# Two chunks per weighting operation in the second pass of a graph attention layer

### What is the reference?

```python
h_src = h[src]                                     # (E, 8, 32)
...
ex = jnp.exp(alpha - amax[dst])                    # (E, 8)
denom = jax.ops.segment_sum(ex, dst, num_segments=n)
attn = ex / jnp.maximum(denom[dst], 1e-10)
out = jax.ops.segment_sum(h_src * attn[..., None], dst, num_segments=n)
return out.reshape(n, H * D) + bias
```

### What was edited?

One weighting now covers two neighbouring chunks: it waits for the rows of both and for the ring slots of both, and signals once. The matmuls and the loads count these signals by pairs. The loop of VectorE weights at even steps alone, and adds one chunk at each step as before.

```diff
         def sums_sync():
             for c in range(NCD):
                 if c >= RB:
-                    sp.wait_ge(msgs_v.s, msgs_v.n(c - RB + 1))
+                    sp.wait_ge(msgs_v.s, msgs_v.n((c - RB) // 2 + 1))
                 sp.dma_start(hs[:, c % RB, :], rows_spill[c]).then_inc(spill.s(c, RB), 16)
 
-        def weighted_rows(eng, c):
-            eng.wait_ge(exps.s, exps.n(c // 4 + 1))
-            eng.wait_ge(spill.s(c, RB), spill.n(c, RB))
+        def weighted_rows(c):
+
+            v.wait_ge(exps.s, exps.n(c // 4 + 1))
+            v.wait_ge(spill.s(c, RB), spill.n(c, RB))
+            v.wait_ge(spill.s(c + 1, RB), spill.n(c + 1, RB))
             if c >= 8:
-                eng.wait_ge(summed.s, summed.n(c - 7))
-            return eng.tensor_tensor(msg[:, c % 8, 0:D].rearrange("p (h d) -> p h d", h=H),
-                                     hs[:, c % RB, :].rearrange("p (h d) -> p h d", h=H),
-                                     lanes(msg[:, c % 8, D:TW], H, HD), ALU.mult)
+                v.wait_ge(summed.s, summed.n(c - 6))
+            two_msgs, r0 = msg[:, c % 8:c % 8 + 2, :], c % RB
+            return v.tensor_tensor(two_msgs[:, :, 0:D].rearrange("p c (h d) -> p c h d", h=H),
+                                   hs[:, r0:r0 + 2, :].rearrange("p c (h d) -> p c h d", h=H),
+                                   two_msgs[:, :, D:TW].rearrange("p c (h o) -> p c h o", o=1)
+                                   .to_broadcast([P, 2, H, HD]), ALU.mult)
...
-                pe.wait_ge(msgs_v.s, msgs_v.n(c + 1))
+                pe.wait_ge(msgs_v.s, msgs_v.n(c // 2 + 1))
...
-                if c < NCD:
-                    weighted_rows(v, c).then_inc(msgs_v.s, 1)
+                if c < NCD and c % 2 == 0:
+                    weighted_rows(c).then_inc(msgs_v.s, 1)
                 c = n - 4
```

### Where does the old version spend its time?

The page is one execution under the profiler, slowest core; times in us unless marked ns, Lnnn a source line. Parts: engine busy times, 40 slices in busy tenths (PEclk is TensorE's granted clock), DMA queues, the critical chain, the costliest instruction groups (busy, mean ns, idle before and its releaser), DMA issues. The chain is left out here.

```text
span 10901.8 us, 118569 instructions
## 1 busy us (share of the span) xinstructions
PE 6748.0 (62%) x28359; PEld 3900.7 (36%) x28359; DVE 6013.4 (55%) x19329; ACT 2961.4 (27%) x9449; POOL 5775.8 (53%) x6086
## 2 busy tenths in 40 slices
PE   3444444455885656666667777774556568856665
PEld 2444443333543334433335111132333333433332
DVE  8555544443003666644444899976555579943334
ACT  1000011001783222200001777862222236600000
POOL 2666666665003666566662788852555530036665
PEclk8666566656997878877777999996666669978888
DMA  3111111111555333333332555542666655523333
GB/s 100 44 48 44 44 50 46 42 45 40 170 178 158 94 94 94 79 99 92 92 92 67 169 172 171 173 120 85 187 184 190 187 134 175 175 69 93 92 92 82
DMA packets 790829, 1189.10 MB, mean 109 GB/s; under 512 B 162029, under 2 KB 633523, under 8 KB 777229
## 3 DMA queue, kind: packets, MB, share of 16 engines
q0 software_dynamic: 246400, 552.44, 19.5%
q1 hardware_dynamic: 543757, 629.10, 17.7%
HBM read 923.59 MB, written 257.40 MB: 108 GB/s over the span
## 5 line engine op out<-in xcount | busy, mean ns | idle before, releaser
L1078 POOL DMA_INDIRECT ring<-scaled_table,idx_s x832 | 787.7, 947 | 1174.7 <-DVEq L188 775.2
L952 POOL DMA_INDIRECT big<-x_table,rec_d_sb x808 | 810.0, 1002 | 1100.4 <-DMA x_table<-big 742.8
L1660 POOL DMA_INDIRECT ring<-att_table,rec_d_sb x808 | 776.6, 961 | 785.2 <-DVE acc L1772 319.8
L1331 PE MATMUL bank<-ring,wts 128*128 128x512 f32 x1664 | 940.8, 650 | 368.3 <-issue 141.3
L307 POOL DMA_INDIRECT rec_s<-acc,big x784 | 795.0, 1014 | 657.6 <-DVE big L532 408.6
L1028 PE MATMUL bank<-iota 128*128 128x512 bf16 x2448 | 1093.4, 447 | 0.0
L1253 POOL DMA_INDIRECT ring<-y_table,idx_s x832 | 813.1, 977 | 402.5 <-DVEq L188 190.8
L307 POOL DMA_INDIRECT rec_d<-x_res,big x784 | 798.6, 1019 | 421.8 <-issue 251.5
L1078 POOL DMA_INDIRECT ring<-h_table,rec_d_sb x808 | 765.7, 948 | 453.5 <-issue 187.0
L1039 PE MATMUL bank<-big,ring 128*128 128x256 f32 x1616 | 622.7, 474 | 481.5 <-issue 307.9
L441 PE MATMUL bank<-big,wts 128*128 128x25 f32 x3136 | 564.8, 324 | 563.3 <-issue 464.4
(11 more groups left out here) (318 smaller groups left out, 14440.6 us busy)
## 6 DMA issues: line engine op xcount, KB each, us to landing
weights_dram<-acc SPq DMA_DIRECT2D x104, 1024.0 KB, 4.5
ring<-weights_dram SPq DMA_DIRECT2D x832, 128.0 KB
rows_spill<-ring SPq DMA_DIRECT2D x808, 128.0 KB
big<-rows_spill SPq DMA_DIRECT2D x808, 128.0 KB, 2.2
ring<-key_dram SPq DMA_DIRECT2D x98, 1024.0 KB
big<-dl_dram SPq DMA_DIRECT2D x50, 512.0 KB
ring<-y_table,idx_s POOLq DMA_INDIRECT x832
ring<-scaled_table,idx_s POOLq DMA_INDIRECT x832
```

The costliest lines, as they stand in the source:

```text
L952: g.indirect_dma_start(out=xg[:, c % RG, :], out_offset=None, in_=x_table, in_offset=bass.IndirectOffsetOnAxis(ap=recd3i[:, c, D_IDX:D_IDX ...
L1078: g.indirect_dma_start(out=slot[:, c % ring_len, :], out_offset=None, in_=table, in_offset=bass.IndirectOffsetOnAxis(ap=index(c), axis=0)) ...
L1331: pe.matmul(ps[6 + u % 2], oh1[c // 4 % 2][:, c % 4, :], mid[:, c % 2, 0:512], start=(c % GS == 0), stop=(c % GS == GS - 1)).then_inc(summ ...
L1660: g.indirect_dma_start(out=ag[:, n % R3, :], out_offset=None, in_=att_table, in_offset=bass.IndirectOffsetOnAxis(ap=recd3i[:, n, D_IDX:D_I ...
```

### How long did it take before?

| what | value |
|---|---|
| time, median of 3 runs | 10922.05 us (10902.74 to 10983.24) |
| profiled execution, its own time | 10903.61 us |
| its span | 10901.8 us |
| DVE busy in the whole span | 6013.4 us (55%) |
| weightings (L1845), first to last start | 8943.1 to 9549.3 us, x808 |
| DVE busy from 9050 to 9450 us, of each 100 us | 90 to 91 us |
| PE busy in the same stretches | 89 to 90 us |
| granted TensorE clock there | 0.98 to 1.00 |

### Faster or slower?

The edit cost 0.79% of the run time.

| | kernel before | changed kernel |
|---|---|---|
| time, median of 22 runs | 10908.96 us (10861.45 to 10983.24) | 11001.06 us (10953.55 to 11048.21) |
| ratio to the kernel before, 95% interval | | 1.0079 (1.0062 to 1.0097) |
| span of the profiled execution | 10901.8 us | 10998.9 us |
| first weighting to last add | 8943.1 to 9552.3 us: 609.2 us | 8957.9 to 9648.9 us: 691.0 us |
| from the last add to the end of the span | 1349.5 us | 1350.0 us |

The changed kernel is 0.8% slower. Of the 97.1 us between the two spans the second pass of the attention holds 691.0 - 609.2 = 81.8 us. Its first weighting starts 14.8 us later after stages that the change doesn't touch; the runs of one kernel spread over more than that. Behind the pass the two are within 0.5 us.

The account below looks back on a forecast made before the run. VectorE was taken to set the pace of the attention's second pass. Longer pairs gave +93 us and hidden register loads -13 us, together +80 us, for a forecast of 11000 us, range 10935 to 11050 us.

Parts of the forecast that it names:

- the sum: Attention's second pass: +93 us for 404 pairs, less 13 us at register loads, gives +80 us, all on the path.
- The saving: VectorE's weightings, second pass: next operation 0.60 us after a wide one against 0.68 us for two, about 0.08 us a pair.
- The longer weighting: VectorE, second pass: it hides 0.26 us more of each of some 51 register loads, -13 us.
- the late adds come from register loads: VectorE, every 16 chunks: an add 1.09 us late is taken for the load of 16 row numbers, which stays.
- the 0.31 us that the second add loses: VectorE, second add of each pair: waits for the first, then address registers; pays 0.65 instead of 0.34 us.
- The forecast's way to no loss: Second add waits only 0.42 us, address ready; a pair stays at 1.36 us, loads' 13 us gained, 10909 us.

### Why the prediction came out as it did

The changed kernel took 11001.06 us where 11000 us were forecast, 0.79% (0.62 to 0.97%) more than the kernel before. The two times agree to 1 us partly by luck: the sum was put on 10922 us, the median of three runs, where 22 runs of the kernel before have 10908.96 us, and the rise was 92 us instead of 80. Point by point:

**The main cause.** Two adds into the sums now follow each other on VectorE, and the second waits for the first to end before the registers for its address are worked out. It starts 0.65 us after the first, with 0.22 us of idle ahead of it, where a weighting in between had let the adds run at a pace of 0.34 us per operation. A kernel that keeps the narrow weightings and only puts them, and the adds, in twos shows it: 111 us slower than the kernel before on the same chip, its pass 105 us longer. A kernel that keeps the wide weightings and frees the second add of its wait and its register work (the sums of odd chunks being left out) has a pass of 562.4 us against 609.2 us before, and takes 0.29% (0.03 to 0.56%) less than the kernel before on the same chip. So neither the wide operation nor TensorE's work by pairs is the cause.

**The saving.** The wide weighting was priced at 0.60 us where two narrow ones took 0.68 us. It is 0.60 us from its start to the next operation's, and it takes 684 ns against 416 ns for a narrow one. So one wide weighting lasts 148 ns less than two narrow ones, but some 80 ns of overlap between neighbours had hidden about half of that already, and the starts give 0.08 us a pair. The Trainium skill, VectorE: DVE Perf Modes, section on the TRN2 errata, gives (N+151)/0.96 ns for an fp32 `tensor_tensor` add of N numbers a partition, and 691 ns measured at 512; the formula makes an estimate of 424 ns at 256. The weightings here, which multiply, agree within 2%.

**The sum.** A pair was forecast at 1.59 us against 1.36 us, +93 us for 404 pairs, and takes 1.59 us. The longer weighting was to hide 0.26 us more of each of 51 register loads. A late add now starts 1.44 us after its weighting (the median of 51), 0.84 us beyond the usual 0.60, where it was 1.09 us beyond the usual; that is 0.25 us a load, or 13 us, as forecast. The sum was +80 us; the pass is 81.8 us longer in the profiled executions. That the late adds come from register loads was a guess, and the trace bears it out: `TENSOR_LOAD` records of some 1.10 us stand at them.

**What the forecast left whole.** It took the 0.31 us that the second add loses (0.65 less 0.34) as one piece. With the register work put ahead of the wait, and the wait made part of the add, the second add starts after 0.46 us: that wait costs 0.12 us, and the wait as an instruction of its own together with working out the address behind it cost 0.19 us more. The forecast's way to no loss had the second add 0.42 us after the first with the address ready, and a pair at 1.36 us. That kernel comes near it: a pair at 1.40 us, and 1.0006 (0.9982 to 1.0029) of the kernel before. The Trainium skill, Perfetto Trace Analysis, section on DVE and Act engine instructions, says that the end of such an instruction in a profile is the moment its writes are acknowledged, and that its semaphore becomes visible after that. By that rule an add that waits can't start before the first has ended, 0.42 us after its start; the trace agrees, with 0.46 us.

### What carries over to other kernels?

Here the weighting between two adds hid the wait of one add for the other, and merging two weightings into one took that cover from every second add. Before merging, look for a stretch where the dependent operations already run alone (here the last four adds of the pass, 0.65 us apart): their spacing is the price. Where an address comes from registers, put the wait at the instruction that needs the data, behind the register work; here that gave back 94 us of the pass.

### What was not expected of the hardware?

A wait as an instruction of its own and the register work behind it have records of 21 and 67 ns, 88 ns together, but cost 0.19 us of each pair where they stood between two adds: with the register work moved ahead and the wait made part of the add, 0.19 us came back. So what lies between such records costs as much as they show. One sequencer load of 16 numbers takes 1.10 us, and where the wait was moved behind it, some 0.31 us more of each was hidden.
